# First experts started from full tiles of the early tokens, with the last tokens' routing inside their loop

**Profiler page.** One profiled execution on the slowest core, in us unless ns is written; L12 is line 12 of the kernel. 1 busy time (PEld: TensorE's weight loads), 2 busy tenths in 40 slices (PEclk: granted clock), 3 DMA queues, 4 the chain that ended last, 5 costly groups with the idle time before them and its releaser, 6 DMA issues. The chain is left out here.

```text
span 700.3 us, 15804 instructions
## 1 busy us (share of the span) xinstructions
PE 530.9 (76%) x4917; PEld 439.2 (63%) x4932; DVE 448.1 (64%) x1262; ACT 355.0 (51%) x895; POOL 336.7 (48%) x459
## 2 busy tenths in 40 slices
PE   2268999999999888764029999999817762289996
PEld 1135666676666666544029999999706652288996
DVE  5557778869987997526703555555268978546663
ACT  2004557655655565532007666766445776065663
POOL 1103344444476356657733555555543456234555
PEclk9559999999999999965559999999958785599999
DMA  6634445444454443008312222222096122423231
GB/s 162 130 73 95 110 113 103 102 97 101 102 125 122 94 105 93 30 11 300 104 46 62 68 68 70 67 64 70 24 259 252 46 77 102 136 72 87 86 94 33
DMA packets 59511, 69.21 MB, mean 99 GB/s; under 512 B 9241, under 2 KB 50657, under 8 KB 57148
## 3 DMA queue, kind: packets, MB, share of 16 engines
q1 hardware_dynamic: 50592, 52.22, 29.2%
q0 software_dynamic: 7168, 14.77, 6.3%
q10 hardware_dynamic: 1692, 1.48, 1.0%
HBM read 45.31 MB, written 23.67 MB: 99 GB/s over the span
## 5 line engine op out<-in xcount | busy, mean ns | idle before, releaser
L644 DVE TENSOR_REDUCE mx<-max_ps 128x2 f32<-128x512 f32 (+1 forms) x192 | 128.4, 688 | 51.4 <-PE max_ps L305 49.2
L1418 ACT ACTIVATE hT<-h_ps,wb 128x128 f32<-128x128 f32 x448 | 121.8, 386 | 27.1 <-PE h_ps L1450 27.1
L485 ACT ACTIVATE pT<-sc_ps 128x1536 f32<-128x1536 f32 x64 | 92.9, 1451 | 76.0 <-PE sc_ps L333 75.6
L1369 DVE COPY wb<-wpack 128x1156 f32 x112 | 85.3, 803 | 66.5 <-issue 63.1
L1450 PE MATMUL h_ps<-xT,wb 128*128 128x128 f32 x896 | 113.2, 281 | 0.9 <-ACT xT L1408 0.9
L1315 POOL DMA_INDIRECT expert_rows<-yt,go x72 | 75.7, 1052 | 74.3 <-DVE go L1361 61.6
L1450 PEld LDWEIGHTS h_ps<-xT,wb 128*128 128x128 f32 x896 | 107.9, 197 | 1.8 <-ACT xT L1408 1.7
L1461 PE MATMUL y_ps<-wb,hT 128*128 128x128 f32 x896 | 108.9, 275 | 0.0
L1461 PEld LDWEIGHTS y_ps<-wb,hT 128*128 128x128 f32 x896 | 104.4, 192 | 0.0
L880 POOL TENSOR_TENSOR turn<-eps 128x1 f32<-128x1 f32 x64 | 12.4, 194 | 143.0 <-ACT pT L485 143.0
L305 PE MATMUL max_ps<-kst,qst 72*128 72x256 bf16 (+1 forms) x512 | 76.9, 256 | 2.5 <-DMA qst<-parts_scratch 1.7
(11 more groups left out here) (257 smaller groups left out, 888.1 us busy)
## 6 DMA issues: line engine op xcount, KB each, us to landing
kst<-parts_scratch SPq DMA_DIRECT2D x48, 192.0 KB
qst<-parts_scratch SPq DMA_DIRECT2D x135, 64.0 KB
wpack<-in_wpack SPq DMA_DIRECT2D x2, 4112.0 KB, 15.8
parts_scratch<-parts SPq DMA_DIRECT2D x16, 384.0 KB, 3.8
xt<-expert_queues SPq DMA_DIRECT2D x40, 129.0 KB, 2.1
xt<-expert_queues SPq DMA_DIRECT2D x72, 64.5 KB, 1.9
back<-expert_rows SPq DMA_DIRECT2D x10, 256.0 KB, 5.0
expert_queues<-rxr,rseats POOLq DMA_INDIRECT x96
```

Source lines behind the costliest of these rows:

```text
L485: nc.scalar.activation(pT[u][:], sc_ps[:].rearrange("p a s -> p (a s)"), ACT.Exp, scale=float(DH) ** -0.5).then_inc(probs_ready, 1)
L644: nc.vector.reduce_max(mx[:, s, h0:h0 + n], max_ps[:, (k + 1) % 2, :].rearrange("p (h k) -> p h k", h=n), axis=AX.X).then_inc(unit_reduced, 1)
L1369: nc.vector.tensor_copy(wb[r][:, s, :], wpack[:, bass.ds(es[s], 1), :].rearrange("p a f -> p (a f)")).then_inc(w_ready, 1)
L1418: last = nc.scalar.activation(hT[par][:, s, c, :], h_ps[par][:, s, c * RT:(c + 1) * RT], ACT.Relu, bias=wb[r][:, s, FF + c:FF + c + 1])
```

**Timings so far.**

| what | value |
| --- | --- |
| time, median of 3 runs | 707.18 us (706.33 to 707.55) |
| profiled execution, its own time | 702.05 us |
| its span in the profile | 700.3 us |
| TensorE (matmul) busy | 530.9 us (76%) |
| VectorE (DVE) busy | 448.1 us (64%) |
| ScalarE (ACT) busy | 355.0 us (51%) |
| GpSimd (POOL) busy | 336.7 us (48%) |

**Reference program.**

```python
x = L0_attn_in_features                                        # 16 x 256 x 128, float32
x = x + _L0_attn_ref(_layernorm(x), Wq, Wk, Wv, Wo)            # 16 heads of 8, causal
x = x + _L0_ffn_ref(_layernorm(x), router_w, router_b, w1, b1, w2, b2)
x = x + _L1_attn_ref(_layernorm(x), wq, wk, wv, wo)            # linear attention
x = x + _L1_ffn_ref(_layernorm(x), w_gate, b_gate, W1, b1, W2, b2)   # best of 8 experts

# _L0_ffn_ref
logits = jnp.einsum('bsd,de->bse', x, router_w) + router_b
top_vals, top_idx = jax.lax.top_k(logits, 2)
# gating: softmax over the two kept logits, 0 elsewhere
h = jax.nn.relu(jnp.einsum('td,edh->eth', xf, w1) + b1[:, None, :])   # 128 -> 512
y = jnp.einsum('eth,ehd->etd', h, w2) + b2[:, None, :]                # 512 -> 128
out = jnp.einsum('etd,te->td', y, gf)
```

**Modification.**

`norm_scales`, `route` and the call of `experts` for the first layer are replaced by one block, `first_experts`, whose 36 iterations are written out instead of looped. The table of expert tiles is made in three phases (`PHASES`): iterations 0 to 9 take expert tiles that are already full from the first 14 token tiles, 10 to 17 full ones from 22, and 18 to 35 the rest from all 32. Phase 0's table is made in the last sequence of the attention, phases 1 and 2 between expert iterations on DVE. The normalisation, logits, choice, ranks and scatters of the last ten token tiles lie between the first expert iterations, on the engines that did them before. The weights' buffer `wpack0` now shares memory with the query and key buffers 0 and 1, and its load starts two sequences before the end of the attention. The results go through 12 buffers (`YRING`) instead of two. Four scatters (`HANDED`) instead of six are issued in the attention's tail, the other twelve of the third group at the start of the new block.

```diff
+HANDED = 4
+YRING = 12
@@ causal_attention, DVE body
+                if b == NSEQ - 1:
+                    count_tiles(nc, t, link, 0)
+                    find_experts(nc, t, link, 0)
+                    find_rows(nc, dve, t, link, 0)
                 if at == "D":
                     take_ranks(g)
@@ causal_attention, SP body
+                if b == NSEQ - 2:
+                    sp.wait_ge(scores_done, NQ * b)
+                    load_pack(nc, sp, t, dram, 0)
@@
+PHASES = ((0, 10), (10, 18), (18, 36))
+def count_tiles(nc, t, link, p):
...
+    if p < len(PHASES) - 1:
+        link(nc.vector.scalar_tensor_tensor(out=ends[:], in0=filled[:], scalar=float(1 - RT), in1=region, op0=ALU.add, op1=ALU.subtract))
+    else:
+        link(nc.vector.tensor_tensor(ends[:], filled[:], region, ALU.subtract))
...
+    link(nc.vector.reduce_sum(tl[:], tcmp[:], axis=AX.X))
+    if p:
+        link(nc.vector.tensor_tensor(tl[:], tl[:], taken[:], ALU.subtract))
...
+def find_experts(nc, t, link, p):
...
+def find_rows(nc, dve, t, link, p):
...
+def first_experts(nc, t, dram, ys):
...
+    W, NI, RING, GT = D + 1, n_tiles(2) // 2, YRING, NT - LATE
+    J = 2 * GT
+    CUTS = ((0, 4), (4, 4), (8, GT - 8))
...
+        @block.gpsimd
...
+            for m in range(HANDED, 2 * ROUTED[-1][1]):
+                handed(m)
+            for i in range(NI):
+                give(i)
+                if 3 <= i < 7:
+                    for m in range(5 * (i - 3), 5 * (i - 2)):
+                        late(m)
...
         @block.sync
+            def load(i):
+                if i == PHASES[0][0]:
+                    sp.wait_ge(t["scattered"], 16 * 2 * ROUTED[-1][0])
+                    sp.wait_ge(t["tabled"], 1)
+                if i == PHASES[1][0]:
+                    sp.wait_ge(t["scattered_b"], 16 * 2 * ROUTED[-1][1])
+                    sp.wait_ge(t["tabled"], 2)
+                if i == PHASES[2][0]:
+                    sp.wait_ge(t["scattered_c"], 16 * J)
+                    sp.wait_ge(t["tails_stored"], 16 * E)
+                    sp.wait_ge(t["tabled"], 3)
...
         @block.vector
...
+            dve.wait_ge(t["packs_loaded"], 32)
+            copy_w(0)
+            late_scales()
+            copy_w(1)
+            late_rows()
+            for i in range(NI + 2):
+                if i >= 2:
+                    take_y(i - 2)
+                if 0 <= i - 1 < NI:
+                    take_go(i - 1)
+                if i + 2 < NI:
+                    copy_w(i + 2)
+                if i == 0:
+                    link(nc.vector.memset(pick[:], 0.0))
+                if i == 1:
+                    count_tiles(nc, t, link, 1)
+                if i == 2:
+                    find_experts(nc, t, link, 1)
+                if i == 3:
+                    find_rows(nc, dve, t, link, 1)
+                if i == 4:
+                    choose_first()
+                if i == 5:
+                    choose_second()
+                if i == 6:
+                    seat()
+                if i == 8:
+                    count_tiles(nc, t, link, 2)
+                if i == 9:
+                    find_experts(nc, t, link, 2)
+                if i == 11:
+                    find_rows(nc, dve, t, link, 2)
+                if i == 13:
+                    set_gates()
...
         @block.scalar
+            act.wait_ge(var_ready, 1)
+            nc.scalar.activation(ntmp[:, 4, ts], ntmp[:, 3, ts], ACT.Sqrt, bias=t["eps"][:]).then_inc(std_ready, 1)
+            take_xT(0)
+            for i in range(NI):
+                if i + 1 < NI:
+                    take_xT(i + 1)
+                relu(i)
+                if i < len(CUTS):
+                    take_rows(i)
...
         @block.tensor
+            transpose_in(0)
+            for i in range(NI + 1):
+                if i == 0:
+                    hidden(0)
+                if i + 1 < NI:
+                    transpose_in(i + 1)
+                if 0 < i < NI:
+                    hidden(i)
+                if 0 <= i - 1 < NI:
+                    second(i - 1)
+                if i < len(CUTS):
+                    turn_rows(i)
+                if i == len(CUTS):
+                    logits()
+                if i == 5:
+                    rank()
@@ program
+            shared = t["wpack0"][:].rearrange("p e f -> p (e f)").bitcast(BF16)
...
-        norm_scales(nc, t, 0, LATE)
-        route(nc, t, 2, 0, dram, LATE, 5, 2)
-        experts(nc, t, 2, 0, ys)
+        first_experts(nc, t, dram, ys)
         bridge(nc, t, dram, ys)
         experts(nc, t, 1, 1, dram["out"])
```

More of the change, by code:

```diff
@@ L799, in prologue @@
                 nc.vector.memset(t["nothing"][:], 0.0)
+                nc.vector.memset(t["pads"][:], 0.0)
+                nc.vector.memset(t["tables"][-1][:], 0.0)
                 dve.wait_ge(consts_loaded, 16 * 10)
@@ new lines, in find_experts, with over_e @@
+def find_experts(nc, t, link, p):
+    _, tl, ends, past, here, ef, first, _, _, _, taken, _ = t["tables"]
+    i, j = PHASES[p]
+    n, cst = 2 * (j - i), t["cst"]
+    o = E + NTHR + n_tiles(2)
+    tix, enum = cst[:, E + NTHR:E + NTHR + n], cst[:, o + E:o + 2 * E]
+    def over_e(a):
+        return a.unsqueeze(2).to_broadcast([P, n, E])
+    link(nc.vector.tensor_tensor(past[:, 0:n, :], ends[:].unsqueeze(1).to_broadcast([P, n, E]), over_e(tix), ALU.is_le))
+    link(nc.vector.reduce_sum(ef[:, 0:n], past[:, 0:n, :], axis=AX.X))
+    if p == len(PHASES) - 1:
+        link(nc.vector.tensor_scalar(ef[:, 0:n], ef[:, 0:n], float(E - 1), None, ALU.min))
+    nc.vector.tensor_copy(t["tidx"][:, 0, 2 * i:2 * j], ef[:, 0:n])
+    link(nc.vector.tensor_tensor(past[:, 0:n, 0:E - 1], past[:, 0:n, 0:E - 1], tl[:, 0:E - 1].unsqueeze(1).to_broadcast([P, n, E - 1]), ALU.mult))
+    link(nc.vector.reduce_sum(first[:, 0:n], past[:, 0:n, 0:E - 1], axis=AX.X))
+    if p:
+        link(nc.vector.tensor_tensor(here[:, 0:n, :], over_e(ef[:, 0:n]), enum.unsqueeze(1).to_broadcast([P, n, E]), ALU.is_equal))
+        link(nc.vector.tensor_tensor(past[:, 0:n, :], here[:, 0:n, :], taken[:].unsqueeze(1).to_broadcast([P, n, E]), ALU.mult))
@@ new lines, in find_rows @@
+def find_rows(nc, dve, t, link, p):
+    _, _, ends, past, here, ef, first, row, left, padf, taken, upto = t["tables"]
+    i, j = PHASES[p]
+    n, cst, tidx = 2 * (j - i), t["cst"], t["tidx"]
+    o = E + NTHR + n_tiles(2)
+    tix, seat_no = cst[:, E + NTHR:E + NTHR + n], cst[:, o + 2 * E:o + 2 * E + 1]
+    row, left, ef, first = row[:, 0:n], left[:, 0:n], ef[:, 0:n], first[:, 0:n]
+    link(nc.vector.tensor_tensor(row, tix, first, ALU.subtract))
+    if p:
+        link(nc.vector.reduce_sum(left, past[:, 0:n, :], axis=AX.X))
+        link(nc.vector.tensor_tensor(row, row, left, ALU.add))
+    link(nc.vector.tensor_scalar(row, row, float(RT), None, ALU.mult))
+    link(nc.vector.scalar_tensor_tensor(out=row, in0=ef, scalar=float(REGION), in1=row, op0=ALU.mult, op1=ALU.add))
+    if p == len(PHASES) - 1:
+        link(nc.vector.tensor_tensor(here[:, 0:n, :], here[:, 0:n, :], t["filled"][:].unsqueeze(1).to_broadcast([P, n, E]), ALU.mult))
+        link(nc.vector.reduce_sum(left, here[:, 0:n, :], axis=AX.X))
+        link(nc.vector.tensor_tensor(row, row, left, ALU.min))
+        link(nc.vector.tensor_tensor(left, left, row, ALU.subtract))
+        link(nc.vector.tensor_tensor(padf[:, 0:n], seat_no.to_broadcast([P, n]), left, ALU.is_ge))
+        link(nc.vector.tensor_scalar(t["pads"][:, 2 * i:2 * j], padf[:, 0:n], float(NOWHERE), None, ALU.mult))
+    else:
+        link(nc.vector.tensor_scalar(upto[:, 1:E + 1], ends[:], float(n), None, ALU.min))
+        if p:
+            link(nc.vector.tensor_tensor(taken[:], taken[:], upto[:, 1:E + 1], ALU.add))
+            link(nc.vector.tensor_tensor(taken[:], taken[:], upto[:, 0:E], ALU.subtract))
+        else:
+            link(nc.vector.tensor_tensor(taken[:], upto[:, 1:E + 1], upto[:, 0:E], ALU.subtract))
+    nc.vector.tensor_copy(tidx[:, 1, 2 * i:2 * j], row).then_inc(t["tabled"], 1)
+    dve.wait_ge(t["tabled"], p + 1)
@@ L1065, in route, with sb @@
+def first_experts(nc, t, dram, ys):
+    W, NI, RING, GT = D + 1, n_tiles(2) // 2, YRING, NT - LATE
+    J = 2 * GT
+    CUTS = ((0, 4), (4, 4), (8, GT - 8))
+    pads, tidx, queue, ident, wpack = t["pads"], t["tidx"], t["queue0"], t["ident"], t["wpack0"]
+    x, mean, rstd, stats, ntmp, top, filled, cst = (t[n] for n in ("x", "mean", "rstd", "stats", "ntmp", "top", "filled", "cst"))
+    rxr, rseats, gates = t["rxr"], t["rseats"], t["gates"]
+    ts = slice(LATE, NT)
     with ExitStack() as ctx:
-        def sb(name, shape, dt):
-            return ctx.enter_context(nc.sbuf_tensor(f"{name}_{w}", shape, dt))
+        def sb(name, shape, n=2, dt=F32):
+            return [ctx.enter_context(nc.sbuf_tensor(f"{name}{i}_0", shape, dt)) for i in range(n)]
@@ L1069, in ps @@
         def ps(name, shape):
-            return ctx.enter_context(nc.psum_tensor(f"{name}_{w}", shape, F32))
```

(205 more changed lines are left out.)

145 lines of the change are left out of this document (60 added, 85 removed).

**Effect.** The kernel now needs 4.3% less time.

The changed kernel takes 676.63 us (median of 4 runs, 674.15 to 677.8) where the kernel before takes 707.37 us: a ratio of 0.9567, 95% interval 0.9547 to 0.9587, 30.7 us less. The profiled execution took 676.95 us with a span of 675.0 us, against 700.3 us before; that pair differs by 25.3 us only, since the profiled execution of before (702.05 us) was 5.3 us quicker than the median of its timed runs.

A forecast was written before the change was run, and what follows sets the result against it. The prediction took the chain of statistics, routing and scatters to bound the start of the experts, and TensorE the loop after it. 42 us gained less about 15 gives some 27 us: 680 us, range 671 to 690.

The forecast's parts named there:

- The removed wait: Between attention and first experts: the routing and scatter chain leaves the path, first expert matmul at about 321 us, gaining 42 us.
- TensorE's added work: In the expert loop, where TensorE is full: transposes, logits and ranks of ten tiles cost about 5 to 6 us.
- DVE's added work: First 14 iterations: added tables, normalisation, choices and seats take some 18 to 20 us of DVE work.
- the stalls: In the expert loop: TensorE waits about 6 to 8 us at the ranks and later, plus 2 us at iteration 18.
- the late scatters: Twenty scatters on GpSimd after the seats end close to when iteration 18 needs them; a 2 us stall is counted.
- DVE's slack: In the loop: about 8 us of slack and a lead of two copies, against DVE's added work.
- the loop's growth: In the expert loop: added TensorE work and stalls give back about 15 us of the 42 us gained.
- the strongest way to be slower: Late scatters on GpSimd hold iteration 18 and the result ring over 40 us, giving about 712 us; slower: 0.03.

**Why the prediction was right.**

The forecast was 680 us, from 671 to 690, and faster; the kernel takes 676.6 us instead of 707.4.

**The main cause, shown.** In the kernel before, TensorE waited 31.3 us, until 362.3 us, for the first expert rows, whose scatters ran one after another on GpSimd until past 356 us. The change lets the experts begin on expert tiles that are already full. The first expert matmul follows the attention's last statistics by 5.9 us instead of 48.5 us: 42.65 us less. With only a wait for the scatters of the tiles 14 to 21 put back ahead of the first load, the kernel took 693.1 us, 16.5 us more. With the early weight load alone in the old kernel it took 704.5 us, no clear difference, and its first expert matmul hardly moved (363.15 against 363.47 us). The written-out loop with more result buffers can't be the cause: the old loop left TensorE idle for only 0.6 of its 139.2 us. The remaining 14 us of the gain, from taking the last ten tiles' routing off the path too, no run took alone.

**The removed wait was sized right.** The prediction put the start of the experts 42 us earlier, at about 321 us in a kernel whose attention ended at 314.9 us, 6.1 us later; the trace shows 5.9 us. The absolute time is 326.8 us only because the attention ended later in that execution.

**TensorE's added work was sized right.** Transposes, logits and ranks of ten tiles were put at 5 to 6 us in a loop whose TensorE is full; its busy time grew by 4.9 us. DVE's added work was put at 18 to 20 us and measures 20.3.

**The term that was mis-sized is the stalls.** The prediction counted 6 to 8 us of TensorE waiting for DVE and 2 us for the late scatters. The waits for DVE are 2.3 us at the ranks and 0.5 us once more; the wait for the late scatters is 1.6 us. Together with the added work the loop grew by 8.9 us where about 15 were expected. That step took DVE's slack from the old loop, with 1.33 us of idle time an iteration ahead of the weight copies; in the written-out loop this is 0.91 us. That the smaller stalls come from this, and this from writing the loop out, is argued from the trace, not tried: the same written-out loop with 2 result buffers instead of 12 shows 1.12 us (39.1 us over 35 iterations), so the buffers may have a part in it.

**Two costs that the prediction did not have.** From the loop's last matmul to the end the changed kernel takes 2.4 us more. Its first matmul after the experts comes after 5.92 us of idle time, where it came after 1.74; after, then before:

```profile
480.90 0.77 PE L1924 MATMUL t_ps<-wq,wkv 64*128 64x128 f32 x2 [5.92 <-PEq L1128]
```

```profile
504.44 0.46 PE L1712 MATMUL t_ps<-wq,wkv 64*128 64x128 f32 x2 [1.74 <-PEq L1263]
```

In the new block GpSimd waits for its own stores before the block ends; the old one left that wait to the next block's loads, so the preparation of the next block ran beside it. This was not tried. The second cost is the 6 us by which the attention ended later in the profiled execution (see the last section).

**How near the sum came, and why.** Without the attention's shift the three parts make 31.3 us (42.65 less 8.92 and 2.43), close to the 30.7 us of the timed runs. The forecast of 27 us took the loop's growth 6 us too large and the end at nothing, where 2.4 us were lost. That it missed by only 3.4 us is in part luck, as these two errors offset.

**What the strongest way to be slower was worth.** The prediction's one way to a slower kernel, at about 712 us, was late scatters on GpSimd that hold back the ring of results. With 2 result buffers instead of 12 the kernel took 709.0 us in one run, with 44 us of DVE waiting for results not yet stored. Part of this is the backlog of the late scatters; 20.7 us of these waits come after 410 us, when the scatters are over, so the small ring costs time by itself too, and the run does not part the two in the total. With twelve buffers DVE had no such wait. The early weight load is as necessary: with the weights loaded after the attention the changed kernel took 694.7 us, 18 us more.

**What to carry to other kernels.**

When a stage waits for all of its input to be distributed, ask which whole tiles are certain to be complete early, and start on them: the gain is the distance to the next wait, and it is found only by asking what becomes last once the first wait is gone (here a weight load that cost at most a few us while it was hidden behind the scatters, and 18 us when it was not). Work moved into a loop is free on an engine only as far as the buffers between it and the others hold its backlog: the late scatters cost 1.6 us of TensorE's time with twelve buffers, and two buffers cost 32 us in all, some of it after the scatters were over. The slack of an engine is read from its idle time by what ended it, and is read anew when the loop changes: here it was 1.33 us an iteration before and 0.91 us after.

**What the runs showed of the hardware.**

A stopped TensorE can pay twice. With two result buffers instead of twelve it stood for 5.96 us up to 386.7 us, and its next 16 matmuls took 3.62 us instead of 1.95; after a stop of 2.90 us up to 376.7 us in the same run they took 1.95. The same pair of durations stands at the loop's start, 3.79 us at a granted clock of 0.50 and 1.95 us at 1.00. The Trainium skill ("TensorE: Matmul & The Clock Gate", section "What's actually happening") lists two states, 1.2 and 2.4 GHz; these durations agree (3.79 is 1.94 times 1.95).

A scatter's span on GpSimd ends before its rows have landed: in the run whose first load waited for the scatters of tiles 14 to 21 too, the last of these scatters has a span of 0.96 us, and the profile puts its landing 2.3 us after its start, 1.3 us after the span's end. The load's wait ended at that time, at 339.4 us, and the load itself left 1.6 us later, at 341.0 us. The Trainium skill ("Perfetto Trace Analysis", section "Summary: the profiler window per engine type") says that for such DMAs the profiler reports up to the end of descriptor generation and hides the data movement; the trace agrees.

The attention's part was not meant to change, but it ended at 320.9 us after and at 314.9 us before. The first softmax activation of the changed kernel starts 2.1 us later (57.13 against 54.99 us), the fourth 4.7 us later (67.21 against 62.52), the last of the 64 5.5 us later (311.38 against 305.92). So the largest single part of the distance, 2.6 us, arises from 55 to 67 us, where TensorE's granted clock differs. From 50 to 60 us it (the sixth figure after the stretch's length) is 0.50 in the changed kernel and 0.80 before; first after, then before, then the old kernel with the weights loaded early:

```profile
50.00:60.00 10.00, 8.33 (x48) 5.59 (x48) 6.12 (x14) 3.36 (x4) 1.34 (x3) 0.50 0.38 83
```

```profile
50.00:60.00 10.00, 8.86 (x71) 6.32 (x76) 6.54 (x12) 5.55 (x7) 2.46 (x6) 0.80 0.47 98
```

```profile
50.00:60.00 10.00, 8.25 (x63) 5.97 (x64) 6.55 (x15) 5.29 (x6) 1.99 (x5) 0.79 0.44 98
```

All four profiled kernels with the new expert block have 0.50 in this stretch (the late rise), both with the old one 0.79 or 0.80 (the early rise); the buffers shared with the weights are not the cause, since the last row is of a kernel that has them too. Whether the late rise belongs to the changed program or to the executions that were profiled stays open: the timed runs moved by 30.7 us, 5.4 us more than the profiled pair, as they might if most timed runs of the kernel before ended their attention late as well, but no profile of it shows that.
